# A decoder layer on eight cores: a ring of four batches cleared by ScalarE, four half-batches of probabilities, and queries loaded in two DMAs

**Profiler page.** The page is one execution under the profiler, slowest core; times in us unless marked ns, Lnnn a source line. Parts: engine busy times, 40 slices in busy tenths (PEclk is TensorE's granted clock), DMA queues, the critical chain, the costliest instruction groups (busy, mean ns, idle before and its releaser), DMA issues.

```text
span 169.0 us, 3513 instructions; the slowest of 8 cores (164.6 to 169.0 us)
## 1 busy us (share of the span) xinstructions
PE 148.3 (88%) x1212; PEld 92.8 (55%) x1212; DVE 123.1 (73%) x327; ACT 113.4 (67%) x258; POOL 60.2 (36%) x118
## 2 busy tenths in 40 slices
PE   6599678855968975999899999999999999999993
PEld 2287446645727533575356446866545765354772
DVE  5547979996999983799898999886946612569411
ACT  3559998987744693488788695767687853926320
POOL 6004678985967774254712410630010000000000
PEclk9999999995599998799999999999999999999999
DMA  4999987262787348621535025101210010000000
GB/s 65 271 304 307 322 266 153 54 138 54 173 182 142 81 127 116 128 66 37 171 104 114 14 68 172 35 0 65 66 31 3 0 34 3 2 0 0 0 31 31
DMA packets 10910, 16.60 MB, mean 98 GB/s; under 512 B 1821, under 2 KB 8365, under 8 KB 10221
## 3 DMA queue, kind: packets, MB, share of 16 engines
q1 hardware_dynamic: 10605, 16.31, 37.2%
q10 hardware_dynamic: 288, 0.08, 0.2%
HBM read 11.49 MB, written 2.88 MB: 85 GB/s over the span
## 4 chain that ended last, share of the span: by engine, by line
PE 54%; DVE 17%; DMA 12%; ACT 6%; issue 5%; SPq 3%; POOL 1%; ACTq 0%; POOLq 0%
PE L L731 8%; PE O L655 8%; PE L L711 6%; DMA qs<-q_parts 6%; PE T L641 6%; PE S L614 6%; PE L L701 5%; DMA ident<-in_ident 4%; DVE mx L1449 4%; DVE rows L1357 2%; PE S L701 2%; PE T L711 2%; DVE rows L1388 2%; PE L L721 2%; DMA q_parts<-q_part 2%
## 5 line engine op out<-in xcount | busy, mean ns | idle before, releaser
L1449 DVE TENSOR_REDUCE mx<-S 128x2 f32<-128x512 f32 x64 | 41.0, 683 | 5.2 <-PE S L614 5.0
L955 ACT ACTIVATE pr<-T 128x512 f32<-128x512 f32 x64 | 35.4, 594 | 10.1 <-PE T L641 9.0
L614 PE MATMUL S<-ks,qs 125*128 125x256 bf16 x128 | 23.7, 277 | 5.8 <-DMA qs<-q_parts 3.6
L641 PE MATMUL T<-qs,ks 128*128 128x256 bf16 x128 | 22.0, 274 | 0.5 <-ACT pr L955 0.5
L614 PEld LDWEIGHTS S<-ks,qs 125*128 125x128 bf16 x128 | 10.2, 99 | 16.8 <-DVE mx L1449 6.9
L655 PE MATMUL O<-pr,vaug 128*32 128x256 f32 x256 | 17.7, 400 | 0.0
L641 PEld LDWEIGHTS T<-qs,ks 128*128 128x128 bf16 x128 | 10.9, 97 | 8.4 <-ACT pr L955 2.8
L731 PE MATMUL L<-w,e 128*128 128x256 f32 x64 | 14.9, 381 | 0.2 <-ACT e L1015 0.2
L731 PEld LDWEIGHTS L<-w,e 128*128 128x128 f32 x64 | 11.7, 190 | 1.9 <-ACT e L1015 0.5
L711 PE MATMUL L<-w,xnT 128*128 128x512 f32 x24 | 11.5, 601 | 0.4 <-ACT s_sb L999 0.4
L701 PE MATMUL L<-w,xnT 128*128 128x512 f32 x24 | 11.3, 600 | 0.0
(11 more groups left out here) (213 smaller groups left out, 309.4 us busy)
## 6 DMA issues: line engine op xcount, KB each, us to landing
w<-in_w SPq DMA_DIRECT2D x3, 1024.0 KB, 13.9
ks<-k_parts SPq DMA_DIRECT2D x12, 192.0 KB
qs<-q_parts SPq DMA_DIRECT2D x8, 288.0 KB
ks<-y_out SPq DMA_DIRECT2D x1, 896.0 KB
qs<-y_out SPq DMA_DIRECT2D x1, 896.0 KB
k_parts<-c_part SPq DMA_DIRECT2D x12, 64.0 KB, 3.1
q_parts<-q_part SPq DMA_DIRECT2D x12, 64.0 KB, 2.1
o_scratch<-o_sb SPq DMA_DIRECT2D x6, 128.0 KB, 2.1
```

What stands on the lines that cost most here:

```text
L614: last = nc.tensor.matmul(s_bank[h % 2][:, qc * D:(qc + 1) * D], qs[0:MAX_ROW, b % RING, HEADS[h], qc * P:(qc + 1) * P], ks[0:MAX_ROW, b % ...
L641: last = nc.tensor.matmul(t_bank[h % 2][:, lc * D:(lc + 1) * D], ks[:, b % RING, HEADS[h], lc * P:(lc + 1) * P], qs[:, b % RING, HEADS[h], ...
L955: nc.scalar.activation(pr[:, h // 4, h % 4, :, :].rearrange("p l q -> p (l q)"), t_bank[h % 2][:], ACT.Exp, scale=SCALE_X).then_inc(exp_do ...
L1449: nc.vector.tensor_reduce(mx[:, b, 2 * HEADS[h]:2 * HEADS[h] + 2], s_bank[h % 2][:].rearrange("p (c l) -> p c l", c=2), AX_X, ALU.max).the ...
```

**Starting point.**

| | before |
|---|---|
| time, median of 3 runs | 172.49 us (169.69 to 173.56) |
| profiled execution: its own time | 170.99 us |
| its span (slowest core) | 169.0 us |
| spans of the eight cores | 164.6 to 169.0 us |
| TensorE busy | 148.3 us (88%) |
| VectorE busy | 123.1 us (73%) |
| ScalarE busy | 113.4 us (67%) |
| GpSimd busy | 60.2 us (36%) |
| chain that ended last | PE 54%, DVE 17%, DMA 12%, ACT 6%, issue 5%, SPq 3% |

**Task.**

```python
def xattn(q, k, v, gamma):            # 8 heads; channels are the 64 tokens, positions the 256 features
    qh = q.reshape(B, h, dq, Lq); kh = k.reshape(B, h, dq, Lk); vh = v.reshape(B, h, dv, Lk)
    sm = softmax(einsum('bhdq,bhdl->bhql', qh, kh) / sqrt(dq))
    return gamma * einsum('bhql,bhdl->bhdq', sm, vh).reshape(B, Dv, Lq)

x = x + attn(layernorm(x), Wq, bq, Wk, bk, Wv, bv, Wo, bo, gates)
x = x + xattn(layernorm(x), ctx, ctx, gamma)
x = x + ffn(layernorm(x), router_w, w1, w2, w3)      # top 2 of 8 experts, silu(x w1) * (x w2) w3
```

**Modification.** The ring has four slots, and ScalarE clears all of them (eight clears rather than four); the two clearing DMAs are gone. `pr` has four buffers of half a batch, so that the exponentials wait for the sums four half-batches back. Each batch's query load is two DMAs: the first two parts wait for their stores, the third for its own. The identity is the first load on ScalarE's queue, and the small constants the second. All slot numbers are set anew; most move by a few places. The entries for GpSimd name the engine those steps had before.

```diff
+    "entropy_terms": (0, 1, 2, 3),
+    "context_rest": (0, 1, 2, 3),
+    "context_lo": (0, 1, 2, 3),
+    "add_out_bias": (0, 1, 2, 3),
...
-    "clear_ks": [2, 29],
-    "clear_qs": [1, 42],
-    "clear_rest": [1, 7],
-    "store_k": [0, 2, 12, 16],
-    "load_k": [3, 9, 14, 28],
-    "store_q": [4, 11, 21, 31],
-    "load_q": [6, 8, 13, 15, 23, 24, 34, 37],
-    "load_m": [10, 18, 22, 26, 33, 38, 39, 45],
+    "clear_ks": [3, 30, 32, 47],
+    "clear_qs": [1, 48, 52, 56],
+    "store_k": [0, 3, 9, 13],
+    "load_k": [1, 8, 19, 27],
+    "store_q": [4, 11, 17, 29],
+    "load_q": [5, 7, 12, 14, 20, 25, 32, 34],
+    "load_m": [10, 16, 18, 23, 30, 35, 37, 42],
...
-        RING = 6
-        BY_SCALAR = 2
+        RING = 4
+        GROUPS = 4
+        CLEARED = 4
...
-        pr = sb("pr", [P, 2, 4, 2, D])
+        pr = sb("pr", [P, GROUPS, 4, 2, D])
...
             def load_q(b):
 
                 u, half = b // 2, b % 2
-                sp.wait_ge(qp_stored[u], 16 * PARTS)
+                sp.wait_ge(qp_stored[u], 16 * (PARTS - 1))
                 if b >= RING:
                     sp.wait_ge(st_ready, HX * (b - RING + 1))
-                elif b < BY_SCALAR:
+                elif b < CLEARED:
                     sp.wait_ge(qs_cleared, b + 1)
-                a = qp_dram[u]
                 row = 2 * HX * D
-                sp.dma_start(qs[0:ROWS, b % RING, :, :].rearrange("p h c -> p (h c)"),
-                             bass.AP(a.tensor, a.offset + half * HX * D, [[row, PARTS * DX], [0, PARTS], [1, HX * D]])).then_inc(q_loaded[b], 16)
+                for first, last in ((0, PARTS - 1), (PARTS - 1, PARTS)):
+                    if last == PARTS:
+                        sp.wait_ge(qp_lo_stored[u], 16)
+                    a = qp_dram[u, first]
+                    sp.dma_start(qs[PARTS * DX * first:PARTS * DX * last, b % RING, :, :].rearrange("p h c -> p (h c)"),
+                                 bass.AP(a.tensor, a.offset + half * HX * D, [[row, (last - first) * DX], [0, PARTS], [1, HX * D]])
+                                 ).then_inc(q_loaded[b], 16)
...
+            act.dma_start(ident[:], t["ident"]).then_inc(ident_in, 16)
             act.dma_start(smalls[:], t["smalls"]).then_inc(small_in, 16)
-            act.dma_start(ident[:], t["ident"]).then_inc(ident_in, 16)
...
-                if h % 4 == 0 and b >= 1:
-                    act.wait_ge(pv_done, 2 * b + h // 4 - 1)
-                nc.scalar.activation(pr[:, h // 4, h % 4, :, :].rearrange("p l q -> p (l q)"), t_bank[h % 2][:],
+                group = 2 * b + h // 4
+                if h % 4 == 0 and group >= GROUPS:
+                    act.wait_ge(pv_done, group - GROUPS + 1)
+                nc.scalar.activation(pr[:, group % GROUPS, h % 4, :, :].rearrange("p l q -> p (l q)"), t_bank[h % 2][:],
                                      ACT.Exp, scale=SCALE_X).then_inc(exp_done, 1)
```

More of the change, by code:

```diff
@@ L61 @@
     "fills": [0],
-    "stats_x": [1, 5, 8, 9],
-    "normalise_x": [2, 6, 10, 14],
+    "stats_x": [1, 5, 7, 8],
+    "normalise_x": [3, 6, 9, 11],
     "setup": [4],
[L65 to L80, removed]
+    "spread_bv": [2],
+    "add_value_bias": [10],
+    "read_norms": [15, 27, 49, 72],
+    "row_max0": [11, 20, 33, 57],
+    "subtract_max0": [12, 8, 16, 31],
+    "row_max1": [14, 24, 35, 61],
+    "differences": [13, 23, 20, 32],
+    "subtract_max1": [16, 10, 18, 33],
+    "row_abs": [17, 25, 48, 75],
@@ L81 @@
+    "row_sum": [18, 22, 36, 84],
+    "row_z": [19, 28, 53, 79],
+    "row_sed": [21, 31, 54, 85],
+    "attended": [26, 34, 59, 86],
+    "stats_x1": [30, 39, 66, 97],
+    "queries": [32, 22, 35, 99],
+    "identity16": [37],
     "cross_max": [
[4 rows of a table removed]
-    ],
-    "residual2": [95, 48, 138, 144],
-    "stats_x2": [96, 121, 140, 146],
-    "scale_x2": [101, 131, 142, 149],
[4 rows of a table added]
+    ],
+    "residual2": [94, 48, 139, 144],
+    "stats_x2": [96, 120, 140, 146],
+    "scale_x2": [101, 132, 143, 149],
     "top_two": [102, 129, 145, 150],
-    "expert_weights": [106, 134, 148, 152],
@@ L92 @@
[L92 to L119, removed]
+    "expert_weights": [105, 134, 148, 152],
@@ new lines @@
+    "hidden0": [108, 137, 151, 154],
+    "split_max": [25, 34, 37, 41, 45, 113, 124, 49],
+    "hidden1": [111, 138, 153, 155],
+    "centre_x2": [44, 125, 142, 147],
+    "residual3": [121, 141, 156, 157],
+    "rsqrt_x": [0, 4, 8, 13],
+    "evacuate_hT": [2, 11, 29, 63],
+    "evacuate_qk0": [5, 18, 34, 68],
+    "evacuate_qk1": [6, 19, 38, 69],
+    "context_hi": [7, 14, 40, 51],
+    "values": [10, 25, 43, 90],
+    "context_mid": [16, 28, 58, 65],
+    "order_weights": [9],
+    "evacuate_scores0": [12, 23, 46, 73],
@@ new lines @@
+    "evacuate_scores1": [15, 27, 50, 77],
+    "exp_plain": [20, 35, 62, 85],
+    "exp_scaled0": [17, 31, 54, 79],
+    "exp_scaled1": [21, 37, 57, 89],
+    "evacuate_probs0": [22, 39, 59, 84],
+    "logs": [24, 42, 70, 103],
+    "evacuate_probs1": [26, 44, 61, 91],
+    "row_weight": [33, 49, 76, 113],
+    "evacuate_aT": [36, 53, 81, 117],
+    "residual1": [29, 38, 64, 95],
+    "rsqrt_x1": [41, 60, 88, 127],
+    "query_hi": [None, 64, 92, 130],
+    "query_mid": [None, 66, 94, 131],
+    "evacuate_max": [67, 87, 98, 109, 133, 143, 151, 167],
@@ L137 @@
+    "evacuate_sums": [86, 107, 115, 129, 149, 162, 175, 184],
+    "inverse_den": [119, 140, 168, 186],
+    "rsqrt_x2": [126, 156, 181, 189],
+    "evacuate_xnT": [128, 154, 185, 190],
+    "second_weight": [132, 163, 188, 191],
+    "silu": [134, 164, 187],
+    "evacuate_hhT0": [137, 172, 193, 197],
+    "evacuate_hhT1": [145, 176, 194, 198],
+    "silu_table": [None, None, None, 192],
+    "silu_half0": [None, None, None, 195],
+    "silu_half1": [None, None, None, 196],
     "keep_clock": [
-        0, 1, 2, 3, 4, 5, 6, 7, 8, 9, 10, 11, 12, 13, 15, 16,
@@ L139 @@
-        17, 18, 20, 21, 22, 23, 30, 31, 32, 33, 34, 35, 39, 42, 43, 48,
-    ],
-    "transpose_x": [14, 25, 41, 64],
-    "project_qk": [19, 29, 47, 69],
+        0, 1, 2, 3, 4, 5, 6, 7, 8, 9, 10, 11, 12, 13, 14, 15,
+        16, 17, 18, 20, 21, 26, 27, 31, 32, 33, 34, 35, 36, 37, 39, 46,
+    ],
+    "transpose_x": [19, 25, 44, 64],
+    "project_qk": [22, 29, 45, 69],
     "project_bv": [24],
-    "project_v": [26, 40, 52, 100],
-    "scores": [27, 37, 53, 80],
-    "norms": [28, 46, 55, 104],
@@ L147 @@
[L147 to L151, removed]
+    "project_v": [23, 41, 52, 99],
+    "scores": [28, 40, 53, 79],
+    "norms": [30, 43, 55, 104],
+    "transpose_probs0": [38, 48, 58, 90],
+    "transpose_probs1": [42, 51, 61, 102],
+    "times_v": [47, 54, 74, 109],
+    "transpose_att": [49, 56, 89, 142],
+    "project_out": [50, 57, 93, 149],
@@ L152 @@
     "cross_scores": [
[4 rows of a table removed]
[4 rows of a table added]
     ],
-    "transpose_max": [70, 99, 114, 132, 162, 179, 200, 225],
+    "transpose_max": [71, 98, 114, 130, 162, 181, 200, 224],
     "cross_probs": [
[4 rows of a table removed]
-    ],
-    "cross_sums0": [87, 118, 140, 157, 192, 207, 229, 243],
-    "cross_sums1": [95, 127, 149, 159, 193, 214, 233, 244],
[4 rows of a table added]
+    ],
+    "cross_sums0": [85, 122, 135, 156, 189, 206, 228, 243],
+    "cross_sums1": [95, 128, 138, 157, 196, 213, 234, 244],
     "transpose_xn": [158, 203, 245, 252],
-    "router": [161, 209, 248, 254],
@@ L169 @@
[L169 to L176, removed]
+    "router": [160, 209, 248, 254],
+    "expert_gate0": [161, 218, 249, 256],
+    "expert_gate1": [164, 221, 250, 261],
+    "expert_value0": [167, 223, 251, 255],
@@ L177 @@
+    "expert_value1": [172, 225, 253, 258],
+    "transpose_hh0": [173, 230, 257, 263],
+    "expert_out0": [178, 237, 259, 265],
+    "transpose_hh1": [184, 231, 260, 264],
+    "expert_out1": [191, 240, 262, 266],
     "gather_nd": [None, None, None, None, None, None, 246, 247],
     "fill_vaug": [0],
-    "clear_ks": [2, 29],
-    "context_rest": [2, 5, 12, 22],
-    "cvalues": [47, 50],
-    "clear_qs": [1, 42],
-    "context_lo": [4, 11, 19, 24],
-    "entropy_terms": [6, 13, 28, 40],
-    "add_out_bias": [1, 3, 20, 30],
@@ L186 @@
[L186 to L190, removed]
-    "clear_rest": [1, 7],
-    "store_k": [0, 2, 12, 16],
-    "load_k": [3, 9, 14, 28],
-    "store_q": [4, 11, 21, 31],
-    "load_q": [6, 8, 13, 15, 23, 24, 34, 37],
-    "load_m": [10, 18, 22, 26, 33, 38, 39, 45],
-    "store_o": [17, 25, 30, 32, 41, 43],
-    "load_nd": [20, 27, 35, 36, 42, 44],
-    "store_out": [40, 46, 47, 48],
+    "clear_ks": [3, 30, 32, 47],
@@ new lines @@
+    "context_rest": [1, 5, 17, 23],
+    "cvalues": [45, 55],
+    "clear_qs": [1, 48, 52, 56],
+    "context_lo": [3, 13, 21, 28],
+    "entropy_terms": [6, 12, 27, 40],
+    "add_out_bias": [2, 4, 19, 39],
+    "row_parts": [7, 14, 29, 42],
+    "row_terms": [9, 15, 30, 43],
+    "query_rest": [None, 24, 36, 46],
+    "query_lo": [None, 26, 38, 47],
+    "load_ones": [2, 6],
+    "store_k": [0, 3, 9, 13],
```

(98 more changed lines are left out.)

**After the run.** Change in run time: +1.8%.

| | before | after |
|---|---|---|
| time, median of 4 runs | 171.09 us (169.52 to 173.56) | 175.17 us (173.05 to 176.36) |
| ratio to the kernel before | | 1.0177, 95% interval 1.0099 to 1.0254 |
| profiled execution: its own time | 170.99 us | 176.16 us |
| its span (slowest core) | 169.0 us | 174.2 us |
| median of the eight cores' spans | 167.3 us | 169.2 us |

The change made the kernel slower, by between 1.0 and 2.5%. In the medians of the cores' spans of the two profiled executions it is 1.9 us.

A forecast was written before the change was run, and what follows sets the result against it. A serial VectorE, ScalarE and DMA chain bounds the kernel to about 65 us, then TensorE. Terms -2 -0.5 +1 +0.5 = -1 us took 172.49 to 171.5 us; reordering's possible half microsecond made it 171.0, range 166.5 to 175.0.

The forecast's parts named there:

- the exchange of identity and constants: At the kernel's start: an earlier identity gains at most 1.82 us, constants now second may land late; entered as zero.
- strongest way to slower: Constants land near 7.9 us, normalisation's chain costs 1.7 us, late key load delays fifth batch 2 us or more: 176 us.
- The split of the query load: Second tile's query load, 6.30 us of the chain, with TensorE waiting: loading in two pieces takes 2 us off.
- The clears: Four more clears of 1.04 us each on busy ScalarE, partly falling into idle time around 45 us: 1 us charged.
- The ring of four slots: Third tile's keys load just ahead of its queries, not some 18 us sooner: 0.5 us charged.
- the probabilities: Four half-batches of probabilities relax a wait that the trace hardly shows: zero.
- the head, up to about 65 us, sets the pace: A serial chain through VectorE, ScalarE and DMA sets the pace until about 65 us, TensorE afterwards; the change must shorten it.

**Why the prediction was wrong.**

The main cause of the slowdown is the exchange of the two first loads on ScalarE's queue, the identity now ahead of the small constants. The exchange alone, made in the kernel before, cost 1.07% (interval 0.69 to 1.45%) or 1.8 us. With the small constants put first again and all the rest of the change kept, the kernel took 1.0006 times the time before (interval 0.9963 to 1.0048), where the whole change took 1.0177 times. It is not the only cause: the median of the cores' spans then still averaged 167.8 us, against 166.8 before the change and 168.8 with all of it, so that about 1 us for a core comes from the rest of the change.

**The step that failed: the exchange of identity and constants was entered at zero.** The prediction saw both sides, that the identity could gain at most 1.82 us and that the constants might crawl beside the weights instead, and wrote zero between them; the exchange measured 1.8 us of loss. The crawl was the thing to expect: the trace of before showed the 64 KB identity, issued together with the first weight load, landing 6.7 us after its issue, and after the exchange the constants took exactly that place. They landed late on every core, with ScalarE's first activation at 7.23 us in the median where it was at 3.40. Their 128 packets of 124 bytes take 13 ns each in the median, but on one core they were spread from 3.45 to 6.93 us, among the first weights' 128 packets of 4 KB, which take 0.16 us each in the median and 0.39 in the mean; with the weights and the loads behind them held back they went through between 2.56 and 2.96 us. The Trainium skill says in "DMA: Bandwidth & Descriptors", section "Queues, rings and completion order", that each DMA engine goes round the queues it has work for packet by packet and finishes a whole packet before it switches. The trace agrees that the queues took turns: over the eight cores the 128 small packets took 2.5 to 4.1 us beside the weights, and 0.4 to 1.5 us without them. The Trainium skill, in the same section, calls 9 to 17 descriptors typical for such a packet. The turns were finer here, if one row is one descriptor: on that core 48 of the 128 rows had started before the first of the 16 engines had ended its share of eight, at 5.35 us.

**The prediction's strongest way to slower had the right mechanism for this.** It named constants as late as the identity was, near 7.9 us, and 1.7 us for the normalisation's chain behind them. ScalarE started at 7.23 us in the median, the normalised input was ready 1.6 us later, and the exchange alone cost 1.8 us. Its second part, 2 us or more for the fifth batch from a late key load, did not show as a wait on a key load. That its sum of 176 us lies near the median of 175.17 us is therefore in part luck; the forecast was 171.0 us, and the top of its range 175.0 us.

**The other half of the identity's step was missed too: its gain could not come in.** Even with identity and constants both early, in the kernel that held the weights back, the first transposes started at 7.5 us in the median against 7.48 before the change. The new table of slots, which sets each engine's order, puts 19 dummy products (multiplications of zeros) ahead of them, 14 before, and the 19 end between 6.9 and 8.4 us on the eight cores. The diff showed the count. And the wait of 1.82 us was the slowest core's; before the change three of the eight cores did not wait for the identity at all. Whether an early identity gains anything behind 14 was not run.

**The split of the query load was over-sized.** It was entered at 2 us, from the slowest core, where TensorE idled for 3.6 us in that stretch; over the eight cores it was 1.76 us, less than was to be gained. With a single load put back, the way from the first to the third batch's scores is 16.1 us instead of 15.9, so it brings about 0.2 us in the one execution of each that was profiled. Most of the stall there did go away, from 1.76 to 0.72 us of idle time between 53 and 65 us in the mean over the cores, but nearly as much of it without the split (0.81 us). So something else in the change closed it, most likely the new order of the queue, which was not run alone.

**The clears were charged 1 us.** With all clears left out the first scores of the cross-attention start 1.3 us sooner, but the median span is the same, 169.25 us against 169.17, in one execution of each. The charge was of the right size for the head; at the end its removal gave nothing while the constants were late.

**The ring of four slots was charged 0.5 us, the probabilities nothing.** The fifth batch's scores start 3.1 us later than before (83.09 against 80.03 us), and still 2.7 us later with the constants put first again (82.68), so the rest of the change delays them by itself; the exchange alone delays them too, by 2.5 us (82.56). No load of keys ends a wait on TensorE there. In the changed kernel that key load does stand directly ahead of the batch's query load: on one core it was issued from 75.10 us for 1.24 us, and the query load at 76.44, where before the change the query load was issued at 75.04. But ring and buffers were not run by themselves, so the 0.5 us charged to the ring is neither shown nor refuted. The parts other than the exchange were forecast to gain 1 us together. In the time they show nothing (1.0006, with 0.4% to either side), and in the cores' spans a loss of 1 us; which of them costs it stays open.

**The premise that the head, up to about 65 us, sets the pace** held in part. With the whole change the first scores of the cross-attention are 2.4 us late and the median span 1.9 us; with the constants first again it is 1.6 and 0.8 us, and with the exchange alone 3.6 and 1.4 us. A delay there shows at the end, but not one for one.

**What to carry to other kernels.**

Here a small load that a whole engine waits for belonged ahead of, or out of the way of, the bulk load issued at the same moment: beside 4 KB packets 15.5 KB took nearly as long as 64 KB (3.5 and 4.2 us), in as many packets. So don't price such a load by its bytes. Before exchanging two loads, read from the trace what the second place costs, since the load that moves there will pay it, and then ask which of the two has the longer work behind it. A wait is worth its length only if the engine that waits has nothing else in its order ahead of that instruction. And where one core sets the time, compare the median of the cores' spans too: here it still showed 1 us that the time did not.

**What was not expected of the hardware.**

15.5 KB in 128 short packets took 3.5 us beside the weight loads and 0.4 us with these held back, with the same queue order; both are the medians over the cores. The identity, 64 KB in 128 packets of 512 bytes, took the same kind of time in the same place: 3.25 to 7.46 us on one core of the kernel before, and 2.16 to 3.15 us on one core of the kernel after, where it was issued first. Four times the bytes in the same number of packets made little difference; the number of packets was not varied.
